# Exponentials kept in PSUM over their scores, and p_low made first in each VectorE step

### What is the reference?

```python
    def _L0_attn_ref(X, W_qkv, W_out):
        ...
        q, k, v = (qkv[..., 0], qkv[..., 1], qkv[..., 2])
        scores = jnp.einsum('bqhd,bkhd->bhqk', q, k) / scale
        weights = jax.nn.softmax(scores, axis=-1)
        attn = jnp.einsum('bhqk,bkhd->bqhd', weights, v)
        return attn.reshape(b, s, h * d) @ W_out
    ...
    h = _layernorm(x, axis=-1) * (1 + ca) + sa
    x = x + ga * _L0_attn_ref(h, L0_attn_W_qkv, L0_attn_W_out)
    h = _layernorm(x, axis=-1) * (1 + cb) + sb
    x = x + gb * _L0_ffn_ref(h, L0_ffn_Wg, L0_ffn_W1, L0_ffn_W2, L0_ffn_W3)
```

### What was edited?

The exponentials of all steps but 1 to 5 are written over their scores in PSUM; `p_high` and `p_low` read them there. `probs` in SBUF is used for steps 1 to 5 alone. ScalarE's exponential no longer waits for p_low of two steps back, except where both steps are GpSimd's; TensorE's scores do, where they waited for the exponential of two steps back. In each step VectorE makes p_low of the step before ahead of the maxima, where it stood behind the second one.

```diff
+        def score_banks(s):
+            return psum[:, SCORE + 2 * (s % 2):SCORE + 2 * (s % 2) + 2, :].rearrange("p a n -> p (a n)")
+
+        def exponentials(s):
+
+            return probs[:, s % 2, :] if s in POOL_LOW else score_banks(s)
+
         def low_part(engine, by, s):
...
-            engine.tensor_tensor(p_low[:, s % SLOTS, :], probs[:, s % 2, :], p_high[:, s % SLOTS, :].bitcast(F32),
+            engine.tensor_tensor(p_low[:, s % SLOTS, :], exponentials(s), p_high[:, s % SLOTS, :].bitcast(F32),
                                  ALU.subtract).then_inc(low_ok[by], 1)
...
             for s in range(STEPS - 1):
...
                 act.wait_ge(scored, s + 1)
-                if s < 2:
-                    act.wait_ge(zt_low_ok, 2 * (s + 1))
-                else:
-                    wait_low(act, s - 2)
-                act.activation(probs[:, s % 2, :], psum[:, SCORE + 2 * (s % 2):SCORE + 2 * (s % 2) + 2, :]
-                               .rearrange("p a n -> p (a n)"), ACT.Exp, scale=DH ** -0.5).then_inc(expd, 1)
+                if s in POOL_LOW:
+                    if s - 2 in POOL_LOW:
+                        wait_low(act, s - 2)
+                    else:
+                        act.wait_ge(zt_low_ok, 2 * (s % 2 + 1))
+                act.activation(exponentials(s), score_banks(s), ACT.Exp, scale=DH ** -0.5).then_inc(expd, 1)
                 act.wait_ge(expd, s + 1)
                 if s >= SLOTS:
                     act.wait_ge(valued, s - SLOTS + 1)
-                act.copy(p_high[:, s % SLOTS, :], probs[:, s % 2, :]).then_inc(high_ok, 1)
+                act.copy(p_high[:, s % SLOTS, :], exponentials(s)).then_inc(high_ok, 1)
...
             for s in range(STEPS):
-                for n, (what, which) in enumerate(step_aux(s)):
+                if s >= 1 and s - 1 not in POOL_LOW:
+                    low_part(dve, "dve", s - 1)
+                for what, which in step_aux(s):
                     if what == "max":
                         maximum(which)
                     else:
                         negative_rows(which)
-                    if n == 1 and s >= 1 and s - 1 not in POOL_LOW:
-                        low_part(dve, "dve", s - 1)
-                if len(step_aux(s)) < 2:
-                    low_part(dve, "dve", s - 1)
                 for w in step_fills(s):
                     take_later(w)
...
                 if s < 2:
                     pe.wait_ge(staged, KEY_CHUNKS)
+                elif n == 0 and s - 2 in POOL_LOW:
+                    pe.wait_ge(expd, s - 1)
                 elif n == 0:
-                    pe.wait_ge(expd, s - 1)
+                    wait_low(pe, s - 2)
```

More of the change, by code:

```diff
@@ L620, in last_step @@
                         act.wait_ge(scored, s + 1)
-                        wait_low(act, s - 2)
                         act.wait_ge(valued, s - SLOTS + 1)
-                    act.activation(probs[:, s % 2, cols], psum[:, SCORE + 2 * (s % 2) + n, :], ACT.Exp, scale=DH ** -0.5
+                    act.activation(exponentials(s)[:, cols], score_banks(s)[:, cols], ACT.Exp, scale=DH ** -0.5
                                    ).then_inc(expd, 1)
@@ L627, in last_step @@
                     act.wait_ge(expd, s + 1 + n)
-                    act.copy(p_high[:, s % SLOTS, cols], probs[:, s % 2, cols]).then_inc(high_ok, 1)
+                    act.copy(p_high[:, s % SLOTS, cols], exponentials(s)[:, cols]).then_inc(high_ok, 1)
             for s in range(STEPS - 1):
@@ L993, in _ @@
                 dve.wait_ge(valued, STEPS - SLOTS)
-                dve.tensor_tensor(p_low[:, slot, cols], probs[:, (STEPS - 1) % 2, cols], p_high[:, slot, cols].bitcast(F32),
+                dve.tensor_tensor(p_low[:, slot, cols], exponentials(STEPS - 1)[:, cols], p_high[:, slot, cols].bitcast(F32),
                                   ALU.subtract).then_inc(low_ok["dve"], 1)
```

### What did one profiled run look like?

How to read it: one execution, slowest core, us unless ns; L and a number is a source line. 1 busy time by engine, 2 the same in 40 slices (tenths; PEclk the granted TensorE clock), 3 DMA queues, 4 the chain that set the end, 5 groups by cost and what they waited for, 6 DMA issues and landing times.

```text
span 302.2 us, 5015 instructions; the slowest of 8 cores (297.3 to 302.2 us)
## 1 busy us (share of the span) xinstructions
PE 272.4 (90%) x1427; PEld 229.5 (76%) x1427; DVE 220.3 (73%) x384; ACT 177.6 (59%) x226; POOL 71.7 (24%) x64
## 2 busy tenths in 40 slices
PE   1397789999999999999999949599999999999986
PEld 1275579998878888888888738378888889997666
DVE  2588965576877778868888898978888654476871
ACT  3476626556665666667566524257567677764671
POOL 5159963570000000000001999600000000000210
PEclk9999979999999999999999988979999999999999
DMA  6940000000000000000075000000000000000000
GB/s 79 301 92 3 0 0 2 0 4 0 0 2 1 0 2 1 0 2 0 0 220 201 0 0 2 0 0 0 2 1 0 4 0 2 0 2 1 0 3 18
DMA packets 3586, 7.16 MB, mean 24 GB/s; under 512 B 588, under 2 KB 1896, under 8 KB 3176
## 3 DMA queue, kind: packets, MB, share of 16 engines
q1 hardware_dynamic: 3560, 6.84, 8.4%
HBM read 6.69 MB, written 0.13 MB: 23 GB/s over the span
## 4 chain that ended last, share of the span: by engine, by line
PE 76%; DVE 9%; issue 8%; ACT 3%; DMA 2%; DVEq 0%; SPq 0%; POOL 0%; ACTq 0%; POOLq 0%
PE psum L1147 10%; PE psum L1282 9%; PE psum L1283 9%; PE psum L1281 9%; PE psum L1323 9%; PE psum L1313 9%; PE psum L1314 9%; DVE p_low L356 3%; DMA x<-x_dram 2%; PE psum L1221 2%; DVE max_parts L812 2%; PE psum L1078 2%; PE psum L1209 1%; PE psum L1066 1%; PE psum L1072 1%
## 5 line engine op out<-in xcount | busy, mean ns | idle before, releaser
L812 DVE TENSOR_REDUCE max_parts<-psum 128x1 f32<-128x512 f32 x128 | 86.8, 689 | 37.0 <-PE psum L1147 34.2
L638 ACT ACTIVATE probs<-psum 128x1024 f32<-128x1024 f32 x63 | 64.7, 1027 | 78.2 <-PE psum L1283 63.7
L356 DVE TENSOR_TENSOR p_low<-probs,p_high 128x1024 fp32r<-128x1024 f32 x58 | 86.5, 1492 | 10.3 <-ACT p_high L643 9.5
L643 ACT CAST p_high<-probs 128x1024 fp32r<-128x1024 f32 x63 | 66.1, 1050 | 8.8
L1281 PE MATMUL psum<-q_high,zt_high 128*128 128x512 f32 (+1 forms) x160 | 60.2, 377 | 0.0
L1282 PE MATMUL psum<-q_low,zt_high 128*128 128x512 f32 (+1 forms) x160 | 56.3, 352 | 0.0
L1283 PE MATMUL psum<-q_high,zt_low 128*128 128x512 f32 (+1 forms) x160 | 56.2, 352 | 0.0
L1147 PE MATMUL psum<-zt_high,q_high 128*128 128x512 f32 x128 | 52.1, 411 | 3.8 <-DVE max_parts L812 3.5
L1313 PE MATMUL psum<-p_high,zv_high 128*128 128x512 f32 (+1 forms) x160 | 54.6, 353 | 0.0
L1314 PE MATMUL psum<-p_high,zv_low 128*128 128x512 f32 (+1 forms) x160 | 54.4, 352 | 0.0
L1323 PE MATMUL psum<-p_low,zv_high 128*128 128x512 f32 (+1 forms) x160 | 41.3, 356 | 3.5 <-DVE p_low L356 3.5
(11 more groups left out here) (148 smaller groups left out, 289.0 us busy)
## 6 DMA issues: line engine op xcount, KB each, us to landing
w<-w_dram SPq DMA_DIRECT2D x3, 1024.0 KB, 11.6
x<-x_dram SPq DMA_DIRECT2D x4, 256.0 KB, 7.5
wk<-wk_dram SPq DMA_DIRECT2D x2, 256.0 KB, 7.9
wq_t<-wq_t_dram SPq DMA_DIRECT2D x2, 256.0 KB, 8.3
wv<-wv_dram SPq DMA_DIRECT2D x1, 512.0 KB, 9.8
wout_pairs<-wout_dram SPq DMA_DIRECT2D x2, 256.0 KB, 9.1
wmod<-wmod_dram SPq DMA_DIRECT2D x1, 256.0 KB, 7.5
wmod<-wmod_dram SPq DMA_DIRECT2D x1, 128.0 KB, 3.0
```

Source lines behind the costliest of these rows:

```text
L356: engine.tensor_tensor(p_low[:, s % SLOTS, :], probs[:, s % 2, :], p_high[:, s % SLOTS, :].bitcast(F32), ALU.subtract).then_inc(low_ok[by], 1)
L638: act.activation(probs[:, s % 2, :], psum[:, SCORE + 2 * (s % 2):SCORE + 2 * (s % 2) + 2, :] .rearrange("p a n -> p (a n)"), ACT.Exp, scal ...
L643: act.copy(p_high[:, s % SLOTS, :], probs[:, s % 2, :]).then_inc(high_ok, 1)
L812: dve.tensor_reduce(max_parts[:, g % 2, n:n + 1], aux_bank(work), AX_X, ALU.max).then_inc(aux_taken, 1)
```

### How long did it take before?

| | before |
|---|---|
| median of 3 runs, us | 303.19 (303.09 to 303.52) |
| profiled execution: time of the slowest core, which is its span, us | 302.2 |
| spans of the other cores, us | 297.3 to 301.5 |
| TensorE matmul busy | 272.4 us, 90% |
| VectorE busy | 220.3 us, 73% |
| ScalarE busy | 177.6 us, 59% |
| GpSimd busy | 71.7 us, 24% |
| p_low on VectorE (L356) x58 | 86.5 us, mean 1492 ns |
| p_low on GpSimd (L356) x5 | 12.9 us, mean 2573 ns |
| exponentials (L638) x63 | 64.7 us, mean 1027 ns |
| p_high (L643) x63 | 66.1 us, mean 1050 ns |
| row maxima (L812) x128 | 86.8 us, mean 689 ns |

### What did the forecast say?

TensorE was taken to set the pace, resting in the attention loop only from 160 to 200 us. 303.2 - 11.2 (idle time and lower clock regained) + 0.5 (small waits) = 292.5 us, range 290.0 to 298.5.

### Did it help?

Run time went down by 3.5%.

| | before | after |
|---|---|---|
| median of 4 runs, us | 303.36 (303.09 to 304.28) | 292.77 (292.06 to 293.70) |
| ratio | | 0.9647, 95% interval 0.9619 to 0.9674 |
| spans of the cores in the profiled execution, us | 297.3 to 302.2 | 289.3 to 290.8 |
| mean granted clock of the cores | 0.977 to 0.994 | 0.999 to 1.000 |
| VectorE busy, us | 220.3 | 202.0 |

Busy times are those of the slowest core, core 0 before and core 1 after.

What follows compares the result with a forecast made beforehand.

Steps and rivals of the forecast that it cites:

- The stretch from 160 to 200 us: Attention loop, 160 to 200 us: TensorE's 8.0 us idle and 3.2 us of lower clock both come back, 11.2 us.
- VectorE waits until GpSimd's instruction has finished: p_low with two SBUF operands: 1.22 us alone, 4.93 us beside a GpSimd tensor_tensor, ending 1.08 us after it.
- p_low from PSUM takes about 1.2 us: All steps but 1 to 5: with one PSUM operand p_low escapes the stall, about 1.2 us, at most 1.38.
- The scores' new wait for p_low: TensorE's scores wait for p_low of two steps back; in an ordinary step over 1 us is spare.
- Small waits: Steps without maxima are shorter and leave a few tenths spare; 0.5 us added there.
- the maxima cost nothing: VectorE's maxima, 2 x 0.69 us, come after p_low in the step; they have two banks, and no cost was added.
- The other way named: Stall stays despite the PSUM operand, holding back scores about 1.5 us earlier at four stalls: about 309 us; slower 0.09.

### Why was the prediction right?

**The main cause is that p_low no longer reads two operands in SBUF.** p_low is the VectorE subtraction that makes the rest of the probabilities. With both operands in SBUF it took up to 5.30 us while GpSimd worked on the FFN weights; with one in PSUM all 58 take 1.215 to 1.227 us on the slowest core, and no more than that on the others. With the exponentials alone put back into SBUF, and the change's waits and order kept, the kernel took 312.47 us instead of 292.77. The placement needs the new order in VectorE's queue: with the old order and the exponentials in PSUM the kernel took 318.97 us.

- *The stretch from 160 to 200 us would give back 8.0 us of TensorE's idle time and 3.2 us of lower clock, 11.2 us.* Right within a few tenths, for that core. The 3.2 us count the clock over the idle time too; over TensorE's busy time in the two slices of 5 us with the lower clock (4.72 us at 0.69 and 4.50 us at 0.68) it is 2.9. On the core that was slowest before, the attention steps 34 to 42, which lie in this stretch, gained 11.5 us, and TensorE is busy for 39.80 of those 40 us at a granted clock of 1.00. With GpSimd's weight work moved behind the loop and nothing else changed, the same steps gained 11.9 us. Before, TensorE's clock fell to 0.69 and 0.68 in the two slices of 5 us that followed slices in which it was busy for 1.20 and 2.01 us. Over the eight cores these steps gained 8.8 to 11.6 us, 9.8 on average; the spans differed before by up to 4.9 us, and the cores end within 1.5 us of each other now. So the forecast took for all cores what the worst one lost: in the profiled executions that one became 12.5 us shorter, but the one that is slowest now, at 290.8 us, had taken 298.7 before and became 7.9 us shorter.
- *VectorE waits until GpSimd's instruction has finished.* Right for GpSimd's tensor_tensors and casts: p_low ends 1.08 us after them. The Trainium skill, SBUF — State Buffer, section "Who interferes with whom", says that a VectorE instruction with two SBUF inputs contends with a GpSimd instruction that reads SBUF, and that one with at most one SBUF input, outside the two-port modes, does not. By that rule the trace agrees: 1.23 us in the middle of a GpSimd tensor_tensor of 4.62 us.
- *p_low from PSUM takes about 1.2 us.* Right: the median is 1.225, against 1.217 from SBUF where nothing held it.
- *The scores' new wait for p_low costs little, since over 1 us is spare.* Right, but only with p_low first in the step. With p_low behind the second maximum, as before, TensorE waited for it in 38 steps and the kernel took 318.97 us, 26 us more.
- *Small waits cost 0.5 us, in the steps without maxima, and the maxima cost nothing, since they have two banks.* The first half was right in size: steps 53 to 62, which have no maxima, lost 0.4 us. The second half failed: p_low ahead of the maxima was put at nothing and cost about 3.0 us, in the five steps in which TensorE transposes a group's row maxima. The transpose needs the bank of a maximum that VectorE, with p_low first, takes later. With p_low put behind that maximum in those steps alone, the loop ended about 3.0 us earlier on every core, and the kernel took 290.48 us (0.958 of the kernel before, against 0.965).
- *Nothing was put down for the start.* Also a miss. Step 0's p_low had stood behind GpSimd's subtraction zv_low (it took 3.95 us at 34.11), and TensorE waited 2.43 us for the maxima behind it. Steps 1 to 8 gained 1.3 to 2.9 us by core, 2.2 on average; between executions in which nothing had changed there, single cores differed by up to 1.8 us, on average by nothing. The gain is that of the placement: with the old order and the exponentials in PSUM these steps gained 2.9 us on average, and with the new order and the exponentials in SBUF they lost 3.1.
- *The other way named was a stall that stays in spite of the PSUM operand, at about 309 us.* It did not come: no p_low on VectorE took longer than 1.23 us.

So 292.5 against 292.77 us is closer than the sum deserved, and the last step to it is luck: about 3.4 us of cost were put at 0.5, and the gain at the start, about 2.2 us, which was left out, covered most of the rest.

What stays open: with only the new order put into the kernel before, the kernel took 311.94 us. The first steps (3.7 us on the core that was slowest before) and the transposes, as after the change, account for part of it; why the steps 34 to 42 lost 2.2 us more on that core, and between nothing and 3.6 us over all cores, was not followed. GpSimd's long instructions of one operand were not timed alone.

### What carries over to other kernels?

Where VectorE and GpSimd work at the same time, look at the maximum of a VectorE group, not at its mean: 58 subtractions with a median of 1.217 us and a maximum of 5.301 were costing 11 us in a stretch where the page shows two dips of TensorE. Leaving one operand in PSUM lifts the stall, but it keeps the PSUM bank busy until its last reader, so that reader has to stand early in its engine's order; against the kernel before, the same placement gained 10.6 us with p_low first in the step and lost 16.5 us with p_low second. Then look at who stands behind the instruction that was moved up: here a transpose once a group, 3 us in all.

### What did the runs show of the hardware?

- A GpSimd instruction with one SBUF operand holds a VectorE subtraction of two SBUF operands too. Beside GpSimd's casts, in the kernel before, it took 1.71 us and ended 1.08 us after the cast. Beside GpSimd's tensor_scalars it took 1.98 to 4.13 us on the slowest core, and there every one that was held, on all cores, ended about 0.65 us before GpSimd's instruction by the profile. So it waits for a fixed point of the instruction that need not be its recorded end. The Trainium skill, Perfetto Trace Analysis, section "GPSIMD Engine Instruction", advises to treat the spans of GpSimd instructions in a profile as unreliable; no run here tells whether the hold ends early or the recorded end is late.
- The hold goes both ways, and who was first decides. In the kernel before, each of GpSimd's casts of 128x2048 started while p_low was at work and took 2.70 us; with GpSimd's long instructions turned into tensor_scalars each cast started before p_low and took 1.90, p_low waiting for it. Beside p_low from PSUM it took 1.89 or 1.90.
- ScalarE was a little faster inside PSUM: the exponential took 1.009 us from PSUM to PSUM and 1.027 from PSUM to SBUF, the rounded copy 1.014 from PSUM and 1.050 from SBUF.
